# FFN weight preparation and rope tables one step later in the fill of a decoder-layer kernel

## The diff under test

The loads are reordered: the inputs of sequence 1, the five remaining projection weights and the rope tables' inputs come before the three FFN weights. The sums and the integers move into `reciprocal` on ScalarE, ahead of the reciprocal of sequences 0 and 1 (steps 1 and 2). The TensorE product that makes the means, with its waits, moves from step 1 to step 2, the rope tables on GpSimd from step 1 to step 2, and the rounding on VectorE from step 2 to step 3. The clip is no longer made on VectorE from bf16 integers at step 4, but on GpSimd at step 3, in place on the rounded f32 values, before the integers are made. The gate and up scales become one VectorE product with a [P, J, 2] result.

```diff
+        gu_scale = sb("gu_scale", [P, J, 2])
+        gate_scale, up_scale = gu_scale[:, :, 0], gu_scale[:, :, 1]
...
 # sync engine, order of the loads
-            for n, (w, t) in enumerate(((wg, G), (wu, G), (wd, INNER // P))):
-                sp.dma_start(stages[n]..., w...).then_inc(stage_loaded[n], 16)
+            load_inputs(1)
             for n in (WO, XQ, XK, XV, XO):
                 load_weight(n, w_loaded)
-            load_inputs(1)
             ... rope and norm-weight loads ...
+            for n, (w, t) in enumerate(((wg, G), (wu, G), (wd, INNER // P))):
+                sp.dma_start(stages[n]..., w...).then_inc(stage_loaded[n], 16)
...
 # GpSimd
+            def weight_clipped():
+                for k, n in enumerate((2, 1, 0)):
+                    pool.wait_ge(round_ready, k + 1)
+                    pool.tensor_scalar(stages[n], stages[n], MAGIC + 1.0, MAGIC - 1.0, ALU.min, ALU.max).then_inc(clip_ready, 1)
...
             def warm(i):
                 if i == 1:
                     matrices()
+                if i == 2:
                     rope_tables()
+                if i == 3:
+                    weight_clipped()
...
 # ScalarE; weight_integers now waits for clip_ready instead of round_ready
             def reciprocal(b):
+                if b == 0:
+                    weight_sums()
+                if b == 1:
+                    weight_integers()
                 act.wait_ge(den2_ready, b + 1)
...
             def warm(i):
                 if i == 1:
                     act.wait_ge(pool_setup, 3)
-                    weight_sums()
-                if i == 3:
-                    weight_integers()
...
 # TensorE
             def warm(i):
-                if i == 1:
+                if i == 2:
                     pe.wait_ge(pool_setup, 4)
                     pe.wait_ge(w_loaded, 16 * 5)
                     pe.wait_ge(abs_ready, 3)
...
-                        pe.wait_ge(dve_setup, 5)
+                        pe.wait_ge(int_ready, 3)
...
 # VectorE
-            def weight_clipped(k, n):
-                dve.wait_ge(int_ready, k + 1)
-                v.tensor_scalar(quantised[n], quantised[n], -1.0, 1.0, ALU.max, ALU.min).then_inc(dve_setup, 1)
-
             def warm(i):
-                if i == 2:
+                if i == 3:
                     weight_scales()
                     for n in (2, 1, 0):
                         weight_rounded(n)
-                if i == 4:
-                    for k, n in enumerate((2, 1, 0)):
-                        weight_clipped(k, n)
...
-                    v.tensor_scalar(gate_scale[:, :], amax_step[:, :], wmean[:, 0:1], None, ALU.mult)
-                    v.tensor_scalar(up_scale[:, :], amax_step[:, :], wmean[:, 1:2], None, ALU.mult)
+                    v.tensor_tensor(out=gu_scale[:, :, :], in0=amax_step[:, :, None].broadcast_to([P, J, 2]),
+                                    in1=wmean[:, None, 0:2].broadcast_to([P, J, 2]), op=ALU.mult)
```

More of the change, by code:

```diff
@@ L173, in build @@
         x_scale = sb("x_scale", [P, J])
-        gate_scale = sb("gate_scale", [P, J])
-        up_scale = sb("up_scale", [P, J])
+        gu_scale = sb("gu_scale", [P, J, 2])
+        gate_scale, up_scale = gu_scale[:, :, 0], gu_scale[:, :, 1]
         x_int = sb("x_int", [P, J, C])
@@ L209, in build @@
         sums_ready = sem("sums_ready")
+        clip_ready = sem("clip_ready")
         int_ready = sem("int_ready")
@@ L375, in _ @@
             sp.dma_start(ctx_t[0][:, :, :], ctx_v[0]).then_inc(ctx_loaded[0], 16)
-            for n, (w, t) in enumerate(((wg, G), (wu, G), (wd, INNER // P))):
-                sp.dma_start(stages[n].rearrange("p (t n) -> p t n", t=t),
-                             w.rearrange("(t p) n -> p t n", p=P)).then_inc(stage_loaded[n], 16)
+            load_inputs(1)
             for n in (WO, XQ, XK, XV, XO):
                 load_weight(n, w_loaded)
-            load_inputs(1)
             sp.dma_start(ropeq[:, :, :, :], rope_q.rearrange("n (j p) d -> p n j d", p=P)).then_inc(rope_loaded, 16)
@@ L388, in _ @@
                                  w[None, 8 - 8 * k:16 - 8 * k].broadcast_to([P, 8])).then_inc(rope_loaded, 16)
+            for n, (w, t) in enumerate(((wg, G), (wu, G), (wd, INNER // P))):
+                sp.dma_start(stages[n].rearrange("p (t n) -> p t n", t=t),
+                             w.rearrange("(t p) n -> p t n", p=P)).then_inc(stage_loaded[n], 16)
             def warm(i):
@@ L615, in tables, with weight_sums, weight_integers @@
                 sc.preload_act_table_set(name)
+            def weight_sums():
+                for n in range(3):
+                    act.wait_ge(stage_loaded[n], 16)
+                    sc.activation(quantised[n], stages[n], ACT.Abs, accum_out=wsum[:, n:n + 1]).then_inc(abs_ready, 1)
+            def weight_integers():
+                for k, n in enumerate((2, 1, 0)):
+                    act.wait_ge(clip_ready, k + 1)
+                    sc.activation(quantised[n], stages[n], ACT.Copy, bias=-MAGIC).then_inc(int_ready, 1)
             def x1_transposed(b):
@@ L779, in body @@
                 tables("silu_and_others")
[L781 to L786, removed]
-                for k, n in enumerate((2, 1, 0)):
-                    act.wait_ge(round_ready, k + 1)
-                    sc.activation(quantised[n], stages[n], ACT.Copy, bias=-MAGIC).then_inc(int_ready, 1)
             def warm(i):
@@ L1259, in ffn_scale @@
                     wait(dve, hu_ready, 2 * b)
-                    v.scalar_tensor_tensor(out=hid_scale[:, :], in0=hmax_rec[:, :], scalar=127.0, in1=up_scale[:, :],
+                    v.scalar_tensor_tensor(out=hid_scale[:, :], in0=hmax_rec[:, :], scalar=127.0, in1=up_scale,
                                            op0=ALU.mult, op1=ALU.mult).then_inc(hscale_ready, 1)
```

## The program it belongs to

```python
x = layernorm(x + rwkv(x, ...))
x = layernorm(x + cross_attention(x, ctx, ...))    # rms_norm and rope on q and k
x = layernorm(x + ffn(x))

def weight_quant(w):                  # per tensor, 256 x 1024
    scale = 1 / clip(mean(abs(w)), 1e-5)
    return clip(round(w * scale), -1, 1) / scale
def act_quant(x):                     # per token
    scale = 127 / clip(max(abs(x), -1), 1e-5)
    return clip(round(x * scale), -128, 127) / scale
bitlinear(x, w) = act_quant(x) @ weight_quant(w).T
ffn(x) = bitlinear(silu(bitlinear(x, w_gate)) * bitlinear(x, w_up), w_down)
```

## Baseline

| | before |
|---|---|
| median of 3 executions | 1153.58 us |
| the three executions | 1153.74, 1147.87, 1153.58 us |
| span of the profiled execution | 1147.4 us, the only time that is given for it |
| mean granted TensorE clock | 0.961 |
| busy: PE / DVE / ACT / POOL | 88% / 84% / 78% / 55% of the span |
| PE busy in 25 to 50 us, 50 to 75 us, 125 to 150 us | 12.45, 12.22, 23.65 us |
| DVE busy in the same stretches | 18.96, 20.12, 22.24 us |
| POOL busy in the same stretches | 10.71, 17.91, 14.92 us |

### One profiled run, no edit

How to read it: one execution, slowest core, us unless ns; L and a number is a source line. 1 busy time by engine, 2 the same in 40 slices (tenths; PEclk the granted TensorE clock), 3 DMA queues, 4 the chain that set the end, 5 groups by cost and what they waited for, 6 DMA issues and landing times. The chain is left out here.

```text
span 1147.4 us, 21276 instructions
## 1 busy us (share of the span) xinstructions
PE 1010.2 (88%) x6434; PEld 749.6 (65%) x6466; DVE 961.8 (84%) x2345; ACT 890.4 (78%) x1654; POOL 632.7 (55%) x1145
## 2 busy tenths in 40 slices
PE   2548899999999999999999999999999999998774
PEld 2336676777776676677776676677776676676551
DVE  2785899998999999999999999998899999895543
ACT  4265788888888888888888888888888888886755
POOL 4364655555566655655565665555566665654300
PEclk7788999999999999999999999999999999998986
DMA  6001101111011111111001111111001111100000
GB/s 228 19 4 24 25 25 33 33 35 34 8 30 34 34 33 33 33 34 34 15 23 35 34 33 33 34 34 35 17 21 34 35 33 33 33 17 12 13 10 18
DMA packets 83109, 36.90 MB, mean 32 GB/s; under 512 B 54837, under 2 KB 82485, under 8 KB 82997
## 3 DMA queue, kind: packets, MB, share of 16 engines
q1 hardware_dynamic: 82997, 35.56, 11.6%
HBM read 24.62 MB, written 8.39 MB: 29 GB/s over the span
## 5 line engine op out<-in xcount | busy, mean ns | idle before, releaser
L500 POOL TENSOR_TENSOR veps<-mv,ln_eps 128x2 f32<-128x2 f32 x96 | 18.9, 197 | 266.1 <-DVE mv L1115 266.1
L945 PEld LDWEIGHTS pb<-v_blk,p_t 128*128 128x128 f32 (+1 forms) x1280 | 149.4, 193 | 9.7 <-ACT p_t L704 9.7
L945 PE MATMUL pb<-v_blk,p_t 128*128 128x51 f32 (+2 forms) x1280 | 152.7, 276 | 2.1 <-ACT p_t L704 2.1
L675 ACT ACTIVATE gate_silu<-pg,gate_scale 128x512 f32<-128x512 f32 x128 | 88.0, 687 | 57.4 <-PE pg L989 55.9
L704 ACT ACTIVATE p_t<-pb 128x512 f32<-128x512 f32 x160 | 90.8, 589 | 43.8 <-PE pb L925 25.4
L1300 DVE TENSOR_REDUCE m_pad<-pb 128x4 bf16<-128x308 f32 x256 | 114.3, 469 | 10.4 <-PE pb L900 10.3
L1237 DVE TENSOR_TENSOR hid<-gate_silu,pu 128x512 f32<-128x512 f32 x128 | 87.7, 685 | 24.6 <-PE pu L989 20.5
L615 ACT ACT_TABLE_LOAD x74 | 94.9, 1283 | 1.3
L1123 DVE SCALAR_TENSOR_TENSOR mix<-dx,vec,x_t 128x256 f32<-128x256 f32 x192 | 86.1, 508 | 5.7 <-POOL dx L557 5.7
L564 POOL TENSOR_TENSOR den_cur<-e_cur,bb 128x512 f32<-128x512 f32 x32 | 37.8, 1182 | 94.1 <-DVE bb L1179 94.0
L850 PE MATMUL pk<-mix,w_sb 128*128 128x256 f32 x256 | 71.8, 407 | 17.0 <-DVE mix L1123 8.8
(11 more groups left out here) (180 smaller groups left out, 2923.6 us busy)
## 6 DMA issues: line engine op xcount, KB each, us to landing
x_t<-xt SPq DMA_DIRECT2D x32, 256.0 KB, 2.8
x_tok<-x SPq DMA_DIRECT2D x32, 256.0 KB, 3.1
out<-outb SPq DMA_DIRECT2D x32, 256.0 KB, 3.4
ctx_t<-ctxt SPq DMA_DIRECT2D x32, 77.0 KB, 3.2
w_sb<-wts SPq DMA_DIRECT2D x8, 256.0 KB, 6.6
v_blk<-v_sb SPq DMA_DIRECT2D x128, 9.6 KB
hid<-wg SPq DMA_DIRECT2D x1, 1024.0 KB, 7.5
hid_int<-wu SPq DMA_DIRECT2D x1, 1024.0 KB, 9.7
```

Source lines behind the costliest of these rows:

```text
L675: sc.activation(gate_silu[:, u % 2, :], pg[:, :], ACT.Silu, scale=gate_scale[:, u // 2:u // 2 + 1]).then_inc(sil_ready, 1)
L945: last = mm(pb[j][:, c0:c0 + NHEAD[n] * VW], p_t[0:k, q, s, j * P:(j + 1) * P], v_blk[p][0:k, g, n, 0:NHEAD[n] * VW], start=q == 0 and s == 0,
```

## Forecast, written ahead of the run

The fill was taken as bound by one dependence chain, the rest as overlapping engines with DVE and PE nearly full. 1153.6 - 6 (fill) - 2.5 (steady part) = 1145 us, range 1137 to 1155.

## Measured

Faster: a run takes 1.3% less time than it did.

The changed kernel takes 1135.99 us (median; 1132.85 to 1141.61), the kernel before in the same comparison 1151.34 us: a ratio of 0.9867 with a 95% interval of 0.9823 to 0.991. That is 15.4 us less, where 8.6 us were forecast.

A forecast was written before the change was run, and what follows sets the result against it.

The forecast's parts named there:

- the price of the merged scale product: Steady part: one of two small DVE products goes; 0.13 us apart, 4 us over 32 batches, 2.5 us counted.
- The fill: Before the five engines overlap: -13 + 7.5 + 2.5 - 3 = -6 us in all.
- the 3 us to be won back behind the integers: ACT applied nmean, ready at 81.7 us, only at 84.92; with the integers moved away, 3.2 us come back.
- the first Ln: ACT, first batch: den early once the roundings move a step later; Ln from 39.44 to near 26 us, 13 us saved.
- The sums: Weight sums on ACT, directly before the first Ln: weights load last but same bytes move; end at 24 to 27 us.
- a filler of idle time: Rope tables on GpSimd: claimed to fit into its idle time; no size given.
- The clip: GpSimd, before q_newton: three 128x2048 clips, estimated 2.5 us each, about 7.5 us, all on the path.
- The integers: ACT, before the second batch's Ln: 1.9 us each, costing perhaps 2.5 us beyond GpSimd's work; 3.2 us back later.
- The danger that was named: GpSimd's clip at 5 us or more each beside DVE, 15 us on the path; about 1155 us; chance of slower 0.07.

## Afterwards

### Why the prediction was right in direction and too small

The change made the kernel 15.4 us faster (1151.34 to 1135.99 us; 10 to 20 us by the interval); the forecast was 8.6 us, and the time fell 1.0 us below the range of 1137 to 1155 us. The step of the forecast that failed is the price of the merged scale product. The forecast put it at 0.13 us a step, 4 us in all, and struck that off to 2.5 us because DVE does not always end the wait. With this product as the only change the kernel took 1144.86 against 1150.48 us, 5.6 us less (3.5 to 6.7 by the interval): nearly every step became 0.19 us shorter, and nothing had to be struck off.

The fill, forecast at 6 us, came out too small as well. With everything but the merged product changed the kernel took 1141.34 against 1150.48 us, 9.1 us less (8.2 to 12.2 by the interval). As far as the profiles show, the term that was mis-sized there is the 3 us to be won back behind the integers, which measured 4.2 to 7.6 us. The main cause of the fill's gain, and of most of the 15.4 us, is that the first Ln, ScalarE's logarithm of the denominator den of sequence 0, no longer waits for den: it starts at 28.3 in place of 39.4 us. With only the moves that free it (sums, PE's product, rounding and loads) the kernel took 1136.60 against 1149.08 us.

Both parts had the right sign and were 3 us short, but this alone would have stayed in the range: 1153.6 - 9.1 - 5.6 is 1138.9 us. The forecast started from 1153.58 us, and in the comparison the kernel before took 1151.34 us; these 2.2 us, and 0.7 us within the spread of the executions, took the time out of the range.

- *The merged product.* The forecast's 0.13 us is the time between the starts of the two products. In fact the stretch from the step size amax_step to the start of x_int, the integers of the activations, shrank from 0.67 to 0.48 us, and nearly every step of the steady part shrank by the same 0.19 us, from 32.21 to 32.02 us. DVE is idle for less than 3 us of a step, mostly in short waits for PE, which did not grow, and what it issues less shows in full. With the two products put behind x_int, where they lengthen no chain to it, the step was 32.20 us: they cost as much in that place as in the old one.
- *The first Ln.* Forecast: Ln moves from 39.4 to about 26 us because the rounding on DVE no longer stands in front of den. Ln moved to 28.3 us and GpSimd's last product for sequence 0 by 12.3 us, so the size was nearly right, but by luck: the cause that was named is only a part of it. With the rounding alone moved, Ln started at 35.9 us, and with sums and PE's product moved too, at 34.7 us. The rest hung on the rope tables, which stood in front of den_cur, an input of den, on GpSimd and waited until 26 us for inputs that were loaded last; the forecast called them a filler of idle time. With sums, rounding and the new order of the loads together, and the rope tables in their old place, Ln started at 27.8 us and the time fell by 12.5 us, though the new order alone cost 1.9 us.
- *The sums.* They were to end at 24 to 27 us and ended at 28.4, because the FFN weights land last; that end, not den, now starts Ln.
- *The clip.* Forecast: 2.5 us each on GpSimd, all on the path. It is 1.89 to 1.95 us each, and nearly all on the path: with the clip alone put back on DVE, the step up to the last product of the second sequence was 5.3 us shorter and the kernel took 1129.01 us, about 7 us less than the changed kernel. This part of the change works against the rest.
- *The integers.* Forecast: 2.5 us lost in front of the second sequence's Ln, 3 us won back in the next step. The step up to the second sequence's last product grew by 8.3 us, of which the clips are 6.0; the trace shows the rest as a wait of 2.16 us of GpSimd for ScalarE's reciprocal, which stands behind the integers. The layer norm that had waited 3 us for them is now applied at once.
- *PE's clock.* It was left out of the forecast. The step after the integers took 36.5 us before at a mean granted clock of 0.76, and 32.3 us in the changed kernel's profile at 0.77: 4.2 us won where 3 were forecast, of which the step behind it gave 2.1 back, at a clock of 0.90 where the kernel before had 1.00. In the profile of the kernel with the fill changes alone, taken in the fastest of that kernel's six executions, the same instructions took 28.9 us at 0.89, which makes it 7.6 us. The four executions of the changed kernel spread in the same way: 1132.85 and 1133.06 us at a mean clock of 0.967, 1138.92 us at 0.962, 1141.61 us at 0.955. Why the clock is granted at other times was not tried.

The danger that was named, a clip of 5 us or more on GpSimd beside DVE's work, did not come about: the longest in any trace here took 2.42 us. Where the clips stood beside DVE's work, it was DVE that lost time.

### What to carry to other kernels

Before crediting a wait to the instruction in front of it, look what stands in front of every input of that instruction: here den had rounding, rope tables and late loads behind one another, and taking away the rounding, with or without the sums, paid about a third of what all together did, and the new order of the loads alone cost time. In a step in which an engine waits for less than a tenth of the time, count what it issues less in full, times the number of steps; and take the price from the whole stretch that changes (here 0.67 to 0.48 us), not from one gap between two starts, which gave a third too little. A GpSimd instruction belongs where neither its own chain nor DVE needs the time; an idle stretch on GpSimd alone is not enough: with the clips put into one, DVE was busy for 26.2 us of the step in place of 18.7, with as many instructions.

### What the runs showed of the hardware that was not expected

- DVE's pair of `tensor_scalar` instructions on 128x256 f32 takes 0.60 us with GpSimd idle, and 3.95 to 4.01 us while GpSimd runs one elementwise instruction behind the other; a bf16 clip of 128x2048 takes 0.68 us and, beside a busy GpSimd, 3.55 us. In the Trainium skill, page "SBUF — State Buffer", section "SBUF: two separate sides", it says that DVE and GpSimd share a port pair which is an exclusive lock, held for a whole instruction by whichever starts first, DVE's 2-port modes among its users. By that rule DVE's instruction waits instead of sharing, and the traces agree in kind: the clip of 3.55 us ended 0.55 us after the last of three GpSimd instructions in a row. That one DVE instruction outlasts several of GpSimd is more than the rule says, and no run here shows in which mode DVE's instructions ran.
- Two tiny DVE products, each shown as 0.22 us long, start 0.13 us apart, and one product of twice the size in their place shortened a step by 0.19 us. The Trainium skill, page "VectorE: DVE Perf Modes", section "Rules for kernel authors", advises to keep the number of operations small where DVE operations follow one another. Here that was worth 5.6 us for one instruction per step.
- GpSimd's two-operation `tensor_scalar` on 128x2048 f32 took 1.89 to 1.95 us in the changed kernel, while DVE's rounding of the same size took 1.28 us undisturbed.
